# Transposes moved from TensorE to the DMA engines, loads put on one queue and the work of all engines re-ordered, in a fused cross-attention and 8-bit feed-forward kernel

## The chip, the cores and the metric

One core of one Trainium2 chip. The metric is device microseconds of one execution. The kernel before: median 81.37 us of three runs (81.00, 81.37, 83.64).

## What is computed

The reference, cut to what matters (B = 4, L = N = 256, C = 128, I = 704):

```python
def xattn(logits, features, Wq, bq, Wk, bk):
    query = einsum('bnc,dc->bnd', features, Wq) + bq
    key = einsum('bnc,dc->bnd', features, Wk) + bk
    attention = softmax(einsum('bnd,bmd->bnm', query, key), axis=-1)
    return einsum('bln,bmn->blm', logits, attention)

def qlinear(qx, scale_x, scale, W, idx, out_idx=None):
    Wr = W[:, idx]
    w_scale = max(abs(Wr), axis=1) / 448
    qw = fp8(Wr / w_scale)
    y = qx * scale_x @ (qw * w_scale).T * scale
    return y if out_idx is None else y[:, out_idx]

x = x + xattn(layernorm(x), ctx, Wq, bq, Wk, bk)
xf = layernorm(x)
qx, sx, sc = reorder_quantize(xf, up_idx)
t = silu(qlinear(qx, sx, sc, w_gate, up_idx, down_idx)) * qlinear(qx, sx, sc, w_up, up_idx, down_idx)
qt, st, sct = reorder_quantize(t, down_idx)
x = x + qlinear(qt, st, sct, w_down, down_idx)
```

## The kernel before, in words

Every engine runs one list of steps, written out by hand at the end of its block (POOL from L421, ACT from L605, DVE from L944, PE from L1272, SP from L299). An engine takes its steps strictly in that order and waits on semaphores; a step is a small function named after what it does.

The tokens form T = 8 tiles of 128 rows (two to each of the four batches); the 704 hidden columns form KC = 6 chunks of 128, the last one with 64 fresh columns. "Rounding" to the 8-bit grid is done in floating point: a magnitude grid is made from the absolute value (ACT makes the absolute value, DVE the grid), the grid is added (sum) and subtracted again (q), the subtraction nearly always on POOL.

- Loads. SP issues wqk, ctx, two of the six blocks of w_gate_up (`load_up(2)`, `load_up(3)`), x, x_t, w_down and the indices (L299 to L311); ACT issues the other four blocks of w_gate_up ahead of its own work (L605 to L608). Behind them SP has only the reload of the re-ordered down weights (L313 to L316) and the eight stores (L318 to L320).
- Attention. `project_q/k`, `scores`, `transpose_att`, `attend` on PE; `score_max`, `spread_of_z`, `residual` on DVE; `exps` and the evacuations on ACT. The layer norms' statistics are DVE's (`bn_stats`, `bn_aggr`), their powers POOL's (`rstd1_of`, `rstd2_of`).
- Gate and up weights, per block k: `peak_of_up` takes two blocks at a time (L806) and waits for both loads; then scale (ACT), grid (DVE), `add_grid_up`, `subtract_up` (POOL), `dequantise` (ACT), `transpose_up` (PE), `evac_up` (ACT), `split_up` (DVE).
- Down weights, per half j of the 256 output rows: `peak_of_down`, `absolute_down`, `grids_down`, `add_grid_down`, `subtract_down` (q_d). `transpose_down(j)` on PE (L1156) writes q_d transposed into a PSUM bank, `evac_down(j)` on ACT (L544) copies it to wdnT. Six `scatter(k)` (L336, indirect DMAs issued by POOL) write wdnT to DRAM in the order of the index; SP reads it back as wdnT_in_order.
- Hidden tiles, i = 0 to 7: `gates(i)`, `ups(i)` on PE, `silu(i)` on ACT (it needs `rowscale_of`, on POOL), `hidden(i)` on DVE (t), `peak_of_t`, `reciprocal_t`, `scales_t`, `absolute_t`, `grids_t`, `add_grid_t`, and `subtract_t(i)` on POOL (q_t). Then `transpose_t(i)` on PE (L1220), `evac_tT(i)` on ACT (L589), `down(i)` on PE (L1230), `scale_y(i)` on DVE, `add_residual(i)` on POOL or DVE, and the store. t, q_t and tT have two buffers each, y two banks. Tile 7 is cut in halves from the grid on (`grids_last`, `add_grid_last`, `subtract_last`, `transpose_last`, `evac_last`, `down_last`).
- `keep_busy(n)` on PE (L1264) is two products of zeros into a bank that nobody reads; only n = 0 waits (for all `silu`). Before the change, n = 0 and 1 stand ahead of `down(3)`, n = 2 ahead of `transpose_last(0)`, and 3 to 7 at the end of PE's list.

A last chunk of 64 columns is handled by `chunk(k)`: it takes the last 128 columns of I, so the products use the rows from P - fresh[k] on.

Of the kernel before, what the change touches and what calls it, by code (L numbers as in the profile page):

```python
# [59 lines left out]
def build(nc, x, x_t, ctx_t, wqk, w_gate_up, w_down, down_idx, out):  # L60
# [10 lines left out]
    LAST = (T - 1) % 2  # L71
    assert L == N and C == P and LT == 2 and NC == 2 and KC % 2 == 0
# [15 lines left out]
    with ExitStack() as ctx:  # L88
# [70 lines left out]
        q_d = sb("q_d", [P, NC, I], BF16)  # L159
# [14 lines left out]
        q_t = sb("q_t", [P, 2, I], BF16)  # L174
# [9 lines left out]
        wT_ps = bank_b[:, 0, :].bitcast(BF16)[:, 0:KC * P]  # L184
# [29 lines left out]
        wdT_ready = sem("wdT_ready")  # L214
# [19 lines left out]
        wdT_evac = sem("wdT_evac")  # L234
# [4 lines left out]
        tT_evac = sem("tT_evac")  # L239

# [46 lines left out]
        def _(sp):  # L287
# [11 lines left out]
            sp.dma_start(wqk_sb[:, :], wqk).then_inc(wqk_in, 16)  # L299
            sp.dma_start(ctx_sb[:, 0:HB * N], ctx_t[:, 0:HB * N]).then_inc(ctx_in[0], 16)  # L300
# [15 lines left out]
            sp.dma_start(wdnT_in_order[:, KC - 1], wdnT_order[chunk(KC - 1)]).then_inc(wdnT_in, 16)  # L316
# [7 lines left out]
        def _(pool):  # L324
# [78 lines left out]
            def subtract_t(i):  # L403
                pool.wait_ge(sum_t_done[i], 1)
                if i >= 2:
                    pool.wait_ge(tT_ready, i - 1)
                nc.gpsimd.tensor_tensor(q_t[:, i % 2], sum_t[:, i % 2], grid_t[:, i % 2], ALU.subtract)\  # L407
# [69 lines left out]
            yscale_of(4)
            yscale_of(5)
# [9 lines left out]
        def _(act):  # L488
# [895 lines left out]
```

## Time and profile before

| what | value |
|---|---|
| runs of the kernel before | 81.00, 81.37, 83.64 us; median 81.37 |
| the profiled execution | 81.17 us, of which the span of the profile is 79.4 us |
| around the span | 1.77 us |
| DVE busy in the span | 68.5 us |
| granted TensorE clock | 1.00 of full speed in every stretch that was read |

All times in the rows are counted from the start of the span. An engine's busy time is the union of its instructions; neighbours on DVE and ACT overlap by about 0.08 us, so the distance from start to start is what a step costs its engine.

### The profile page before, as it was taken

What the parts mean: (1) busy time and instruction counts of PE and PEld (TensorE: products, weight loads), DVE (VectorE), ACT (ScalarE), POOL (GpSimd) and SP (SyncE); (2) the same over time, 40 slices, a digit from 0 to 9 for tenths busy, and PEclk for the clock granted to TensorE, in tenths of its full rate; (3) what the DMA queues carried; (4) which work ended last, traced back from release to release, by engine and by line L of the source; (5) the groups of instructions that cost most, each with busy time, mean ns of one, the idle gap of its engine ahead of it and who ended that gap; (6) DMA issues with size and microseconds to landing.
All of it is one profiled execution on the core that took longest, in us unless ns stands there. A gap on an engine that the chain in (4) does not pass through costs nothing. (4 is left out here: it accounts for less than half of the span.)

```text
span 79.4 us, 1413 instructions
## 1 busy us (share of the span) xinstructions
PE 64.7 (82%) x415; PEld 51.9 (65%) x415; DVE 68.5 (86%) x176; ACT 53.1 (67%) x104; POOL 53.8 (68%) x66
## 2 busy tenths in 40 slices
PE   4928494589949896499398999979999999967896
PEld 4911360478649565375397798958888888844575
DVE  1007799999999999999999999999999999999850
ACT  0605919999989999987990856984850876744310
POOL 5000006979993999969597988999903994399950
DMA  1899999900000000000020201023000003002143
GB/s 18 260 403 398 336 393 404 323 12 0 0 0 8 8 0 0 0 0 0 0 66 0 66 0 33 17 89 113 8 0 4 0 0 132 0 0 72 64 145 124
DMA packets 5239, 6.94 MB, mean 87 GB/s; under 512 B 656, under 2 KB 3600, under 8 KB 5232
## 3 DMA queue, kind: packets, MB, share of 16 engines
q1 hardware_dynamic: 4464, 5.45, 20.2%
q10 hardware_dynamic: 576, 1.05, 3.5%
q0 software_dynamic: 192, 0.36, 1.5%
q8 instruction: 3, 0.05, 0.3%
q14 instruction: 4, 0.03, 0.1%
HBM read 5.44 MB, written 1.41 MB: 86 GB/s over the span
## 5 line engine op out<-in xcount | busy, mean ns | idle before, releaser
L407 POOL TENSOR_TENSOR q_t<-sum_t,grid_t 128x704 bf16<-128x704 f32 x7 | 10.7, 1532 | 6.0 <-DVE sum_t L905 5.9
L386 POOL TENSOR_TENSOR sum_w<-sum_w,grid_w 128x512 f32<-128x512 f32 x5 | 6.2, 1251 | 10.7 <-ACT sum_w L541 10.7
L579 ACT ACTIVATE act_g<-gate_ps,rowscale 128x704 f32<-128x704 f32 x8 | 6.8, 847 | 8.1 <-PE gate_ps L1197 8.1
L1197 PE MATMUL gate_ps<-w_hi,qxT 128*128 128x352 f32 x32 | 10.8, 339 | 1.5 <-issue 1.4
L1197 PE MATMUL up_ps<-w_hi,qxT 128*128 128x352 f32 x32 | 10.7, 337 | 0.1
L1197 PE MATMUL up_ps<-w_lo,qxT 128*128 128x352 f32 x32 | 10.3, 323 | 0.0
L1197 PE MATMUL gate_ps<-w_lo,qxT 128*128 128x352 f32 x32 | 10.2, 322 | 0.0
L810 DVE TENSOR_REDUCE peak_w<-wup_sb 128x4 f32<-128x1024 f32 x3 | 3.6, 1216 | 5.7 <-DMA wup_sb<-w_gate_up_dram 5.7
L593 ACT ACTIVATE tT<-bank_b 128x768 bf16<-128x768 bf16 x7 | 5.7, 808 | 3.7 <-PE bank_b L1227 3.7
L1140 PE MATMUL bank_c<-attT,xT 128*128 128x256 f32 x32 | 7.7, 385 | 0.2 <-DVE x L746 0.2
L340 POOL DMA_INDIRECT wdnT_order<-wdnT,idx_sb x6 | 6.4, 1061 | 1.8 <-issue 1.6
L1197 PEld LDWEIGHTS gate_ps<-w_hi,qxT 128*128 128x128 f32 x32 | 6.0, 188 | 2.1 <-issue 1.6
L875 DVE TENSOR_TENSOR t_sb<-up_ps,act_g 128x704 f32<-128x704 f32 x8 | 7.1, 887 | 0.2
L880 DVE TENSOR_REDUCE peak_t<-t_sb 128x1 f32<-128x704 f32 x8 | 7.0, 878 | 0.0
L390 POOL TENSOR_TENSOR q_w<-sum_w,grid_w 128x512 bf16<-128x512 f32 x6 | 6.9, 1161 | 0.2
L905 DVE SCALAR_TENSOR_TENSOR sum_t<-t_sb,s_t,grid_t 128x704 f32<-128x704 f32 x7 | 6.6, 952 | 0.3
L1197 PEld LDWEIGHTS up_ps<-w_hi,qxT 128*128 128x128 f32 x32 | 6.0, 188 | 0.8 <-issue 0.5
L586 ACT ACTIVATE abs_t<-t_sb 128x704 bf16<-128x704 f32 x8 | 6.3, 790 | 0.2
L1140 PEld LDWEIGHTS bank_c<-attT,xT 128*128 128x128 f32 x32 | 5.8, 190 | 1.1 <-issue 0.4
L541 ACT ACTIVATE sum_w<-wup_sb,s_w 128x256 f32<-128x256 f32 x12 | 5.3, 498 | 1.7 <-DVE s_w L756 1.7
L1178 PE MATMUL bank_a<-ident,sum_w 128*128 128x128 f32 x24 | 3.7, 278 | 3.2 <-DVE w_lo L865 3.0
L1197 PEld LDWEIGHTS gate_ps<-w_lo,qxT 128*128 128x128 f32 x32 | 6.0, 188 | 0.0
(109 smaller groups left out, 181.7 us busy)
## 6 DMA issues: line engine op xcount, KB each, us to landing
wup_sb<-w_gate_up_dram ACTq DMA_DIRECT2D x4, 256.0 KB, 5.3
xT<-x_t_dram SPq DMA_DIRECT2D x2, 512.0 KB, 8.8
x_sb<-x_dram SPq DMA_DIRECT2D x4, 256.0 KB, 9.8
out_dram<-x_sb SPq DMA_DIRECT2D x8, 128.0 KB, 1.7
wdn_sb<-w_down_dram SPq DMA_DIRECT2D x1, 704.0 KB, 9.1
ctx_sb<-ctx_t_dram SPq DMA_DIRECT2D x2, 256.0 KB, 5.5
wup_sb<-w_gate_up_dram SPq DMA_DIRECT2D x2, 256.0 KB, 5.7
wdnT_in_order<-wdnT_order SPq DMA_DIRECT2D x1, 320.0 KB, 2.9
```

What stands on the lines that cost most here:

```text
L340: nc.gpsimd.indirect_dma_start(out=wdnT_order, out_offset=bass.IndirectOffsetOnAxis(ap=idx_sb[0:fresh[k], k:k + 1], axis=0), in_=wdnT[0:fr ...
L386: nc.gpsimd.tensor_tensor(sum_w[:, k], sum_w[:, k], grid_w[:, k], ALU.add).then_inc(sum_w_done[k], 1)
L390: nc.gpsimd.tensor_tensor(q_w[:, k], sum_w[:, k], grid_w[:, k], ALU.subtract).then_inc(q_w_done, 1)
L407: nc.gpsimd.tensor_tensor(q_t[:, i % 2], sum_t[:, i % 2], grid_t[:, i % 2], ALU.subtract)\
L579: nc.scalar.activation(halves(act_g[:, i % 3]), gate_ps[:, :, 0:IH], ACT.Silu, scale=rowscale[:, i:i + 1]).then_inc(silu_done, 1)
L586: nc.scalar.activation(abs_t[:, i % 2], t_sb[:, i % 2], ACT.Abs, scale=GRID)\
L593: nc.scalar.activation(tT[:, i % 2], tT_ps, ACT.Copy).then_inc(tT_evac, 1)
L875: nc.vector.tensor_tensor(halves(t_sb[:, i % 2]), up_ps[:, :, 0:IH], halves(act_g[:, i % 3]), ALU.mult).then_inc(t_done, 1)
L880: nc.vector.tensor_reduce(peak_t[:, i:i + 1], t_sb[:, i % 2], AX_X, ALU.max, apply_absolute_value=True).then_inc(peak_t_done, 1)
L905: nc.vector.scalar_tensor_tensor(sum_t[:, j], t_sb[:, j], s_t[:, col], grid_t[:, j], ALU.mult, ALU.add)\
L1140: last = nc.tensor.matmul(xm_ps[:, j], xT[:, b, c, j * P:(j + 1) * P], attT[:, b, c], start=(c == 0), stop=(c == NC - 1))
L1197: last = nc.tensor.matmul(ps[:, h, 0:IH], qxT[:, b, c, j * P:(j + 1) * P].bitcast(F32R), w[:, c, a, h * IH:(h + 1) * IH].bitcast(F32R), st ...
```

## The change

Seven edits.

1. `transpose_down(0)` and `(1)` leave PE, and `evac_down` leaves ACT. SP issues a transposing DMA instead, from q_d to wdnT, SBUF to SBUF; q_d is padded to 768 columns, and DVE clears the padding once. `scatter(0)` waits for both DMAs.
2. `transpose_t(0)` to `(5)` and `evac_tT(0)` to `(5)` are replaced in the same way (q_t to tT). Tiles 6 and 7 still go through PE and ACT.
3. All loads are issued by SP, in a new order; ACT issues none.
4. `peak_of_up` takes one block (six instructions where there were three).
5. The chunks of q_t, tT and wdnT_in_order begin at multiples of 128 and use the first rows.
6. All five lists of steps are in a new order. `place_ident` comes behind the first scores on PE; four more products of zeros (`keep_warm(4)`) come ahead of them.
7. All eight `keep_busy` stand between `down(3)` and `transpose_t(6)`.

```diff
+    BY_DMA = 6
...
-        q_d = sb("q_d", [P, NC, I], BF16)
+        q_d = sb("q_d", [P, NC, KC * P], BF16)
...
-        q_t = sb("q_t", [P, 2, I], BF16)
+        q_t = sb("q_t", [P, 2, KC * P], BF16)
...
+            load_ctx(0)
+            load_wqk()
+            load_up(0)
+            load_up(1)
             load_up(2)
             load_up(3)
-            sp.dma_start(ctx_sb[:, HB * N:], ctx_t[:, HB * N:]).then_inc(ctx_in[1], 16)
+            load_x(0)
+            load_ctx(1)
             load_xT(0)
-            load_x(0)
...
+            load_up(4)
+            load_up(5)
+            load_down()
+            load_x(2)
+            load_x(3)
             load_x(1)
             load_xT(1)
...
+            load_idx()
+
+            def transpose_down(j):
+                if j == 0:
+                    sp.wait_ge(pad_ready, 1)
+                sp.wait_ge(q_d_done, j + 1)
+                sp.dma_start_transpose(wdnT[:, :, j * P:(j + 1) * P], q_d[:, j, :]).then_inc(wdT_in, 16)
+
+            transpose_down(0)
+            transpose_down(1)
             sp.wait_ge(wdnT_scattered, 16 * KC)
...
+            def transpose_t(i):
+                if i == 0:
+                    sp.wait_ge(q_pad_ready, 1)
+                if i >= 2:
+                    sp.wait_ge(y_ready, i - 1)
+                sp.wait_ge(q_t_done[i], 1)
+                sp.dma_start_transpose(tT[:, i % 2], q_t[:, i % 2]).then_inc(tT_in[i], 16)
+
+            transpose_t(0)
...
+            transpose_t(5)
             ov = out.rearrange("b (j p) n -> (b j) p n", p=P)
...
                     pool.wait_ge(idx_in, 16)
-                    pool.wait_ge(wdT_evac, NC)
+                    pool.wait_ge(wdT_in, 16 * NC)
...
             def subtract_t(i):
                 pool.wait_ge(sum_t_done[i], 1)
-                if i >= 2:
-                    pool.wait_ge(tT_ready, i - 1)
+                if 2 <= i < BY_DMA + 2:
+                    pool.wait_ge(tT_in[i - 2], 16)
...
             def subtract_last(h):
                 pool.wait_ge(sum_last_done, h + 1)
-                pool.wait_ge(tT_ready, T - 2)
+                pool.wait_ge(tT_in[BY_DMA - 1], 16)
...
-            def peak_of_up(p):
-                pair = slice(2 * p, 2 * p + 2)
-                dve.wait_ge(wup_in[2 * p], 16)
-                dve.wait_ge(wup_in[2 * p + 1], 16)
+            def peak_of_up(k):
+                dve.wait_ge(wup_in[k], 16)
...
             def down(i):
-                pe.wait_ge(tT_evac, i + 1)
+                if i < BY_DMA:
+                    pe.wait_ge(tT_in[i], 16)
+                else:
+                    pe.wait_ge(tT_evac, i + 1 - BY_DMA)
...
             pe.wait_ge(warm_ready, 2)
...
+            keep_warm(WARM_UP)
             project_k(0)
             project_q(0)
+            keep_warm(4)
             scores(0)
             scores(1)
+            place_ident()
...
-            down(1)
             gates(6)
             ups(6)
+            down(1)
+            down(2)
             gates(7)
-            transpose_t(3)
-            down(2)
             ups(7)
-            transpose_t(4)
+            down(3)
             keep_busy(0)
             keep_busy(1)
...
+            keep_busy(7)
+            transpose_t(6)
+            down(4)
+            down(5)
+            down(6)
+            transpose_last(0)
+            transpose_last(1)
+            down_last(0)
+            down_last(1)
```

DVE's new list near the start: `peak_of_up(0)`, `(1)`, `reciprocal_up(0)`, `scales_up(0)`, `peak_of_up(2)`, `(3)`, ..., `score_max(0)`, `peak_of_up(4)`, `(5)`, `score_max(1)`, `reciprocal_of_z(0)`, `reciprocal_up(2)`, `spread_of_z(0)`, `peak_of_down`. POOL's around the scatters: `subtract_down(0)`, `(1)`, `add_eps2(0)`, `subtract_x(0)`, `rstd2_of(0)`, `scatter(0)`, `rowscale_of(0)`, `(1)`. DVE's at the end: `hidden(6)`, `scale_y(1)`, `peak_of_t(6)`, ..., `add_grid_t(5)`, `hidden(7)`, `scale_y(2)`, `add_grid_t(6)`, `peak_of_t(7)`, `reciprocal_t(7)`, `scales_t(7)`, `grids_last(0)`, `(1)`, `add_residual(2)`, `add_grid_last(0)`, `scale_y(3)`, `scale_y(4)`, `add_grid_last(1)`, `subtract_last(1)`.

## Rows read from the trace of the kernel before

**Rows 1.** The page: busy time, share of the span and instructions of each engine.

```profile
PE 64.7 (82%) x415; PEld 51.9 (65%) x415; DVE 68.5 (86%) x176; ACT 53.1 (67%) x104; POOL 53.8 (68%) x66
```

**Rows 2.** Windows over the span: stretch, length, busy time by engine, clock, DMA.

```profile
0.00:5.89 5.89, 3.39 (x14) 3.02 (x15) 0.22 (x2) 1.49 (x2) 1.04 (x9) 1.00 0.69 226
5.89:15.00 9.11, 5.89 (x20) 3.10 (x20) 8.18 (x19) 6.45 (x17) 2.36 (x3) 1.00 1.04 381
15.00:35.00 20.00, 15.97 (x97) 12.85 (x97) 20.00 (x63) 19.31 (x48) 17.11 (x16) 1.00 0.05 14
35.00:75.00 40.00, 36.06 (x263) 30.19 (x261) 38.75 (x92) 25.20 (x39) 31.82 (x37) 1.00 0.10 30
75.00:79.40 4.40, 3.41 (x26) 2.72 (x26) 1.39 (x3) 0.60 (x2) 1.44 (x3) 1.00 0.44 149
```

**Rows 3.** Timeline of DVE, 5.8 to 16 us: start, length, line, what, idle before.

```profile
5.89 1.22 DVE L810 TENSOR_REDUCE peak_w<-wup_sb 128x4 f32<-128x1024 f32 x1 [4.89 <-DMA wup_sb<-w_gate_up_dram]
...
8.39 2.35 DVE L810 TENSOR_REDUCE peak_w<-wup_sb 128x4 f32<-128x1024 f32 x2 [0.86 <-DMA wup_sb<-w_gate_up_dram]
...
14.30 1.61 DVE L840 TENSOR_REDUCE peak_d<-wdn_sb 128x2 f32<-128x1408 f32 x1
15.83 0.17 DVE L752 RECIPROCAL rec_w<-peak_w 128x4 f32<-128x4 f32 x1
```

**Rows 4.** DMA issues: what, queue, KB each, median us from issue to landing.

```profile
x_sb<-x_dram SPq DMA_DIRECT2D x4, 256.0 KB, 9.8
out_dram<-x_sb SPq DMA_DIRECT2D x8, 128.0 KB, 1.7
wdn_sb<-w_down_dram SPq DMA_DIRECT2D x1, 704.0 KB, 9.1
ctx_sb<-ctx_t_dram SPq DMA_DIRECT2D x2, 256.0 KB, 5.5
...
wdnT_in_order<-wdnT_order SPq DMA_DIRECT2D x1, 320.0 KB, 2.9
```

**Rows 5.** Windows of the first loads, columns as in rows 2.

```profile
2.00:4.00 2.00, 2.00 (x11) 1.80 (x9) 0.00 (x0) 1.39 (x2) 0.00 (x0) 1.00 0.85 263
4.00:6.00 2.00, 0.56 (x2) 0.30 (x2) 0.10 (x1) 0.10 (x1) 0.00 (x0) 1.00 1.06 408
```

**Rows 6.** The page: ACT's copies of the transposed tiles.

```profile
L593 ACT ACTIVATE tT<-bank_b 128x768 bf16<-128x768 bf16 x7 | 5.7, 808 | 3.7 <-PE bank_b L1227 3.7
```

**Rows 7.** Timeline of POOL and ACT around the first scatter.

```profile
32.82 1.52 POOL L394 TENSOR_TENSOR q_d<-sum_d,grid_d 128x704 bf16<-128x704 f32 x1
...
37.29 0.34 POOL L373 TENSOR_TENSOR rowscale<-rstd,peak_x 128x2 f32<-128x2 f32 x2
38.34 1.19 POOL L340 DMA_INDIRECT wdnT_order<-wdnT,idx_sb  x1 [0.70 <-issue]
...
40.76 0.85 ACT L579 ACTIVATE act_g<-gate_ps,rowscale 128x704 f32<-128x704 f32 x1
```

**Rows 8.** Timeline of DVE, 63 to 77 us.

```profile
63.33 0.89 DVE L875 TENSOR_TENSOR t_sb<-up_ps,act_g 128x704 f32<-128x704 f32 x1
...
65.54 0.94 DVE L905 SCALAR_TENSOR_TENSOR sum_t<-t_sb,s_t,grid_t 128x704 f32<-128x704 f32 x1
...
72.34 0.48 DVE L936 SCALAR_TENSOR_TENSOR y_sb<-bank_c,yscale,down_scale 128x256 f32<-128x256 f32 x1
...
73.59 0.90 DVE L926 TENSOR_TENSOR q_t<-sum_t,grid_t 128x320 bf16<-128x320 f32 x1
...
76.82 0.42 DVE L941 TENSOR_TENSOR x_sb<-y_sb,x 128x256 f32<-128x256 f32 x1
```

**Rows 9.** Timeline of POOL and PE near the end.

```profile
69.54 1.52 POOL L407 TENSOR_TENSOR q_t<-sum_t,grid_t 128x704 bf16<-128x704 f32 x1 [1.46 <-DVE sum_t L905]
...
71.12 0.51 PE L1227 MATMUL bank_b<-identb,q_t 128*128 128x128 bf16 x6 [0.69 <-POOL q_t L407]
```

**Rows 10.** The chain that ended last, its last piece.

```profile
76.26 2.43 PE gate_ps L1269 x20
```

More of the change, by code:

```diff
@@ L239, in build @@
         tT_evac = sem("tT_evac")
+        tT_in = [sem(f"tT_in{i}") for i in range(BY_DMA)]
+        q_pad_ready = sem("q_pad_ready")
         dve_step = sem("dve_step")
@@ L612, in _ @@
             scale_up(0)
+            scale_up(1)
             evac_q(0)
-            scale_up(1)
             scale_up(2)
+            scale_up(3)
             exps(0)
-            scale_up(3)
+            exps(1)
             evac_k(1)
-            exps(1)
             evac_attT(0)
@@ L924, in subtract_last @@
                 dve.wait_ge(sum_last_done, h + 1)
[L925 removed]
+                dve.wait_ge(tT_in[BY_DMA - 1], 16)
                 nc.vector.tensor_tensor(q_t[:, LAST, part(h)], sum_t[:, LAST, part(h)], grid_t[:, LAST, part(h)],
@@ L942, in add_residual @@
                     .then_inc(out_ready[i], 1)
+            nc.vector.memset(q_d[:, :, I:], 0.0).then_inc(pad_ready, 1)
+            nc.vector.memset(q_t[:, :, I:], 0.0).then_inc(q_pad_ready, 1)
             nc.vector.memset(zero[:, :], 0.0).then_inc(warm_ready, 1)
@@ L1074, in _ @@
             reciprocal_t(7)
-            scale_y(3)
             scales_t(7)
             grids_last(0)
+            grids_last(1)
             add_residual(2)
             add_grid_last(0)
-            grids_last(1)
+            scale_y(3)
             scale_y(4)
@@ L1154, in transpose_qx @@
                 last.then_inc(qxT_ready, 1)
-            def transpose_down(j):
-                pe.wait_ge(q_d_done, j + 1)
-                if j:
-                    pe.wait_ge(wdT_evac, j)
-                else:
-                    pe.wait_ge(k_evac, 2)
-                for k in range(KC - 1):
-                    nc.tensor.transpose(wT_ps[:, k * P:(k + 1) * P], q_d[:, j, k * P:(k + 1) * P], identb[:, :])
-                nc.tensor.transpose(wT_ps[P - fresh[KC - 1]:, (KC - 1) * P:], q_d[:, j, (KC - 1) * P - fresh[KC - 1]:(KC - 1) * P],
-                                    identb[:, :])
-                last = nc.tensor.transpose(wT_ps[0:fresh[KC - 1], (KC - 1) * P:], q_d[:, j, (KC - 1) * P:],
-                                           identb[:, :])
-                last.then_inc(wdT_ready, 1)
             def transpose_up(k):
@@ L1251, in transpose_last @@
                 for k in range(h * KC // 2, (h + 1) * KC // 2):
-                    last = nc.tensor.transpose(tT_last_ps[h][:, k], q_t[:, LAST, chunk(k)], identb[:, :])
+                    last = nc.tensor.transpose(tT_last_ps[h][:, k], q_t[:, LAST, k * P:(k + 1) * P], identb[:, :])
                 last.then_inc(tT_last_ready, 1)
@@ L1269, in keep_busy, with keep_warm @@
                     nc.tensor.matmul(gate_ps[:, 0, 0:P], warm_w[:, :], warm_w[:, :], start=True, stop=True)
+            def keep_warm(n):
+                for _ in range(n):
+                    nc.tensor.matmul(scores_ps[0][:, 0, 0:P], warm_w[:, :], warm_w[:, :], start=True, stop=True)
             pe.wait_ge(warm_ready, 2)
-            for _ in range(WARM_UP):
-                nc.tensor.matmul(scores_ps[0][:, 0, 0:P], warm_w[:, :], warm_w[:, :], start=True, stop=True)
-            place_ident()
+            keep_warm(WARM_UP)
             project_k(0)
             project_q(0)
+            keep_warm(4)
             scores(0)
             scores(1)
+            place_ident()
             project_q(1)
```

293 lines of the change are left out of this document (135 added, 158 removed).

## The prediction, made before the changed kernel was run

> **What bounds the kernel now.** I read the page's first part, then the windows, then DVE's timeline. DVE has the most work, 68.5 of 79.4 us [rows 1], and the windows say where it is not at work [rows 2]: all of the lead but 0.22 us of 5.89; 9.11 - 8.18 = 0.93 us between 5.89 and 15; nothing between 15 and 35; 40 - 38.75 = 1.25 us between 35 and 75; and 3.0 us behind 75, most of them behind its last instruction, which ends at 76.82 + 0.42 = 77.24 [rows 8]. The last store follows it: 1.7 us from issue to landing [rows 4]. So the kernel is: wait for weights, 71 us of nearly unbroken DVE, one store. Between 15 and 35 ACT is almost as full (19.31 of 20), between 35 and 75 PE is (36.06 of 40). The sum below is made against the profiled execution, 81.17 us (79.4 and 1.77 around it); the median of the runs is 81.37, 0.2 higher.
>
> So a part of the change counts only by (a) when DVE may start, (b) the 0.93 + 1.25 us of gaps, (c) new waits, and (d) the last 14 us, where DVE, POOL, PE and ACT form one chain.
>
> **The loads (edits 3 and 4), -0.9 us.** Before, DVE's first peak starts at 5.89, and it then waits 0.86 us for the next pair at 8.39 [rows 3]. In the new order up blocks 0 and 1 lie behind ctx half 0 and wqk: 256 + 129 + 512 = 897 KB, 0.92 MB. About 0.56 MB move by 4.0 us (18 GB/s in the first two us, then 263), the other 0.36 at 408 GB/s [rows 5]: moved at 4.9. The landing comes later by about 0.7 to 1.2 us (0.7 is my estimate for block 1 before; w_down gives 1.2, below): block 1 lands at about 5.8, block 0 some 0.6 before. With one instruction a block the peaks of both are done by 6.4 instead of 7.11 (5.89 + 1.22, rows 3). From 7.11 to `peak_of_down` at 14.30 DVE has 7.2 us, 0.86 of it that wait: 6.3 us of work. To it come 0.2 for three more instruction starts (a pair costs 1.15 start to start, two singles should cost 1.2 together) and `reciprocal_up(2)`. It could reach `peak_of_down` at 6.4 + 6.5 = 12.9. But w_down does not come sooner: its place in the bytes is the same, 129 + 512 + 1536 + 512 + 256 + 704 = 3649 KB up to its end, before (both queues) and after (one). It landed at 4.35 (its issue) + 9.1 = 13.45 [rows 4]. So `peak_of_down` starts at 13.45 instead of 14.30, and with the reciprocal that is now ahead of it the lead is 0.9 us; the half us of slack covers new waits for ACT there (`exponents_up(0)` waits for two `scale_up`, `score_max(0)` for the scores behind `evac_q`). The bounds: 0 (DVE full between 15 and 35 but delayed by a late x_t, block 4 or 5, which now land at 10 to 11 us by the same bytes) and 1.5 (if w_down's landing is 0.6 sooner because one queue replaces two). ACT without its four issues starts its table load sooner; it then waits for PE's projection anyway, so nothing.
>
> **PE and ACT relieved (edits 1 and 2), -0.6 us.** ACT loses eight copies of about 0.8 us [rows 6], PE eight groups of transposes of 0.5 [rows 9]. None of it is DVE's work. Between 15 and 35 DVE has no gap, so the gain there is nothing. Between 35 and 75 the most it can give is DVE's 1.25 us of gaps [rows 2]; I take half, 0.6, because the other half are waits of DVE for its own results and for POOL, which gets no relief. Bounds 0 and 1.25.
>
> **The price of a transposing DMA, L.** Nothing in the trace transposes by DMA. From below: the store of 128 KB, SBUF to DRAM with nothing queued, 1.7 us; nearest in size: the reload of 320 KB, 2.9 us [rows 4]; the tile here is 192 KB. From above: six blocks of 128x128 one after the other at a store's 1.7 each, 10.2; the x loads, queued, took 9.8. I take L = 3.0, near the reload. Below nothing it can't be, as a data path is needed in any case.
> The Trainium skill ("VectorE: DVE Perf Modes", section "The three transpose paths") gives 1309 ns for one 128x128 bf16 transpose by DMA against 390 on TensorE; no row here shows it. If the six blocks of a tile overlapped, L would be near my 3.0; if each cost its own 1.3, L would be 7.9, an estimate from that page, and that is the slow rival below. "DMA: Bandwidth & Descriptors" (section "Latency and other measured facts") gives 261 GB/s for such transfers, 0.75 us for 192 KB, on the side of the short one.
>
> **Where L is hidden, and up to which size.** Down weights: q_d(1) is ready at 34.3 [rows 7], some 0.9 us earlier after. `scatter(0)` then stands ahead of `rowscale_of(0)` and blocks POOL until the DMA lands, at 33.4 + L. Rowscale follows at 33.4 + L + 1.2 + 0.3, and `silu(0)` wants it at 40.76 - 0.9 = 39.9. So L up to 4.9 is free; beyond, one us for one.
> Tiles: count from H, the start of `hidden(6)` (63.33 before, rows 8). Each engine's steps up to there seem uncritical: tile 0 to 2 have q_t several us ahead of their `down`. Then: `ups(6)` ends about H - 0.5, `down(1)` 0.8 later, and only then may SP issue tile 3 (y_ready): tT_in[3] at H + 0.35 + L. `subtract_t(5)` waits for it; its other input ends at H + 3.15 (65.54 + 0.94, rows 8). With 1.5 us for the subtraction, q_t(5) is ready at H + 4.65 or H + 1.85 + L, and tT_in[5] lands L later: at most H + 1.85 + 2L once L is over 2.8. `subtract_last(1)` waits for it and was at 73.59, H + 10.26 [rows 8]. So L up to 4.2 is free and beyond it every us of L costs two. With 3.0 nothing is lost here. What is queued behind these SP waits is the stores: the first goes 4 us later than before, but the last is the one that counts.
>
> **`keep_busy` (edit 7), +0.5 us.** It becomes real work in front of a chain. Twenty passes took 2.43 us at the end of the list [rows 10], 0.12 each, where only the span's last 1.5 us lay behind them; eight calls are 32 passes, 3.9 us. `down(3)` ends at H + 4.2 to H + 4.4 (`ups(7)` has to wait for `hidden(6)`, or tile 3's DMA for L = 3), so `transpose_t(6)` can't start before H + 8.2. Before it started at 71.12, H + 7.8, released by POOL's subtraction (69.54 + 1.52, rows 9). `down(4)` follows it in the list, and `scale_y(4)` on DVE, behind which `add_grid_last(1)` and `subtract_last(1)` queue, was at 72.34 [rows 8], H + 9.0; it moves to about H + 9.5. That is on the chain to the end. Bounds: 0 (PE further ahead of DVE) and 1.2 (L = 3.7). All else in the tail keeps its order, and clock windows read 1.00 throughout [rows 2]; the passes stand nearer the end, so I expect 1.00 to stay.
>
> **Nothing:** the two clears of padding run in the 5 us in which DVE waits for loads; zero rows instead of overlapping chunks don't change a product's length; `place_ident` and `keep_warm` lie in PE's wait for projections and scores.
>
> **The sum.** 81.17 - 0.9 - 0.6 + 0.5 = 80.2 us, made against the profiled execution; against the median's 81.37 that is 1.2 us or 1.4% less.
>
> **The rivals.**
> - A: lists that fit (0.25). The lead stays, all 1.25 us of gaps close, `keep_busy` costs nothing: 81.17 - 0.9 - 1.25 = 79.0. For it: PE and ACT are what DVE's gaps after 35 wait for. Against: DVE's chain peak, reciprocal, scale, grid has gaps of its own.
> - B: the lead is lost on the way (0.18). A wait in the stretch from 15 to 35, where DVE and ACT are both full, or POOL held at `scatter(0)`, takes 0.9: 81.2. For it: POOL has 17.11 of 20 us there and its order changed most.
> - C, the slow side (0.17): L is long. The place is the loop q_t, DMA, `down`, buffer free, DMA; the price is 2 us for each us of L beyond 4.2. L = 4.7 eats the gain; L = 6 gives 80.2 + 3.6 = 83.8. For it: no row shows a transposing DMA, and L enters twice. Against: the 2.9 us of the reload.
> - That the edit doesn't do what it says, SP's six transposes running one behind the other with each waiting for the last `down`, is C's mechanism as well.
>
> **How the numbers follow.** Forecast 80.2 with 0.40, its own range 79.4 to 80.9. About 2% of 81.37, 1.6 us, is what a measurement tells from no change, so faster means under 79.7, slower over 83.0. Faster: A's 0.25 less a little, and 0.14 of the forecast's lower part: 0.38. Slower: the C with L over 5.6: 0.12. Within 2%: 0.50. The range leaves out the long half of C and the best of A: 78.5 to 82.8.
>
> **What would show it.** Right: the first peak near 5.2 us; `peak_of_down` starting at about 13.4 behind a wait for w_down; transposing DMAs landing in about 3 us; `scale_y(4)` or `transpose_t(6)` released by `keep_busy`; DVE's last instruction at about 76.2. Wrong: SP or POOL waiting on tT_in, `subtract_last` released by a DMA, ACT waiting for rowscale, a clock under 1.00 in the tail, or a span shorter than 77.5.

## The result: slower by 3.5%, and where the time goes in the profile after

The changed kernel takes 84.46 us (median of 10 runs, 83.79 to 86.76) beside 81.36 for the kernel before (10 runs, 80.96 to 83.64): ratio 1.035, 95% interval [1.030, 1.041]. The prediction said 80.2, at most 82.8. Its profiled execution took 84.79 us, with a span of 82.9. One thing about the spread has to be known: apart from disturbed runs, those of a kernel in which TensorE's mean granted clock was 0.979 instead of 1.00 took 0.5 to 1.0 us longer by their medians (before, in one comparison: 81.95 against 80.93; one kernel below, `c_tiles_old`, lost only 0.2), and none of twelve runs of the changed kernel had 1.00 (0.94 to 0.98).

The page, busy time by engine, answers to [rows 1]; under it the rows of the granted clock (tenths) and of the bytes moved, in 40 slices of 2.07 us:

```profile
PE 64.7 (78%) x373; PEld 52.0 (63%) x373; DVE 70.2 (85%) x181; ACT 48.2 (58%) x96; POOL 52.0 (63%) x66
...
PEclk9999999999999999999999957999999999999997
...
GB/s 26 264 220 344 335 386 393 381 86 0 0 4 0 4 0 55 40 71 32 0 63 32 32 0 32 16 174 95 70 37 95 4 61 128 8 95 190 52 151 114
```

ACT lost 4.9 us of work and TensorE 42 instructions, as intended. DVE, the bound, got 1.7 us more. The windows, cut as in [rows 2]:

```profile
0.00:5.83 5.83, 4.64 (x15) 3.60 (x16) 0.34 (x5) 1.49 (x2) 1.05 (x9) 1.00 0.58 160
5.83:15.00 9.17, 6.06 (x24) 3.55 (x22) 8.20 (x23) 6.21 (x17) 3.21 (x3) 1.00 1.02 363
15.00:35.00 20.00, 15.52 (x90) 12.64 (x91) 19.90 (x62) 18.84 (x45) 15.16 (x16) 1.00 0.17 50
35.00:75.00 40.00, 34.38 (x219) 30.02 (x218) 37.07 (x86) 20.00 (x31) 28.36 (x34) 0.96 0.35 56
75.00:82.90 7.90, 4.07 (x32) 2.18 (x29) 4.70 (x10) 1.68 (x3) 4.16 (x5) 0.92 0.37 125
```

DVE's idle time in 35 to 75 grew from 1.25 to 2.93 us, where the change was expected to halve it. The start, DVE's timeline beside [rows 3]:

```profile
5.83 0.69 DVE L831 TENSOR_REDUCE peak_w<-wup_sb 128x2 f32<-128x512 f32 x1 [4.70 <-DMA wup_sb<-w_gate_up_dram]
7.17 0.69 DVE L831 TENSOR_REDUCE peak_w<-wup_sb 128x2 f32<-128x512 f32 x1 [0.66 <-DMA wup_sb<-w_gate_up_dram]
...
14.97 1.61 DVE L861 TENSOR_REDUCE peak_d<-wdn_sb 128x2 f32<-128x1408 f32 x1
```

The first peak is of one block and still starts only 0.06 us before the pair's did, and `peak_of_down` starts at 14.97; before it was 14.30, forecast 13.45. It does not wait for w_down, which had landed at 14.92: DVE has no idle time there, `spread_of_z` ends at 15.06. Here is the middle (start, length, engine, line, what, idle before): first POOL before, then POOL, TensorE and DVE after.

```profile
40.93 1.19 POOL L379 TENSOR_TENSOR q_x<-sum_x,grid_x 128x512 bf16<-128x512 f32 x1
```

```profile
39.78 1.20 POOL L382 DMA_INDIRECT wdnT_order<-wdnT,idx_sb  x1 [2.26 <-DVE peak_x L796]
...
44.34 0.96 POOL L382 DMA_INDIRECT wdnT_order<-wdnT,idx_sb  x1 [0.30 <-issue]
45.32 1.17 POOL L421 TENSOR_TENSOR q_x<-sum_x,grid_x 128x512 bf16<-128x512 f32 x1
...
46.85 1.15 POOL L421 TENSOR_TENSOR q_x<-sum_x,grid_x 128x512 bf16<-128x512 f32 x1
...
53.31 1.53 POOL L451 TENSOR_TENSOR q_t<-sum_t,grid_t 128x704 bf16<-128x704 f32 x1
```

```profile
46.54 0.40 PE L1178 MATMUL bank_d<-identb,q_x 128*128 128x128 bf16 x4 [1.39 <-POOL q_x L421]
48.06 0.61 PE L1178 MATMUL bank_d<-identb,q_x 128*128 128x128 bf16 x4 [1.12 <-POOL q_x L421]
...
48.87 0.49 PE L1209 MATMUL gate_ps<-w_lo,qxT 128*128 128x352 f32 x1
...
52.09 0.32 PE L1209 MATMUL up_ps<-w_lo,qxT 128*128 128x352 f32 x1
```

```profile
48.12 0.48 DVE L792 TENSOR_SCALAR grid_x<-abs_x,s_x 128x256 bf16<-128x256 bf16 x2 [0.82 <-ACT abs_x L570]
...
52.45 0.89 DVE L896 TENSOR_TENSOR t_sb<-up_ps,act_g 128x704 f32<-128x704 f32 x1 [1.38 <-PE up_ps L1209]
53.26 2.34 DVE L926 SCALAR_TENSOR_TENSOR sum_t<-t_sb,s_t,grid_t 128x704 f32<-128x704 f32 x1
55.52 0.87 DVE L901 TENSOR_REDUCE peak_t<-t_sb 128x1 f32<-128x704 f32 x1
```

Three things are to be seen. First, `scatter(0)` to `scatter(3)` stand ahead of `subtract_x(1)` on POOL, which starts at 45.32 instead of 40.93, so TensorE idles twice; and in TensorE's new list `transpose_qx(2)` stands ahead of `gates(2)`, which of the rounded x needs q_x(1) alone, so that the products for `hidden(2)` wait for q_x(2) too. DVE's two long waits in this stretch, 0.82 and 1.38 us, follow from it. Second, behind the idle time TensorE's products take 0.49 us instead of 0.32, the clock being granted at 0.50 (the lower of its two levels, 1.2 of 2.4 GHz) from 48 to 50 us. Third, `add_grid_t(1)` takes 2.34 us instead of 0.94, ending 0.76 us behind POOL's subtraction (53.31 + 1.53 = 54.84).

To compare the rest, I took the window from `hidden(0)` to the end of DVE's last instruction, of the kernel before and of the one after:

```profile
42.66:77.24 34.58, 32.15 (x237) 26.81 (x236) 32.55 (x68) 19.68 (x28) 26.97 (x32) 1.00 0.14 42
```

```profile
42.62:80.81 38.19, 32.88 (x216) 27.62 (x214) 34.14 (x69) 15.48 (x22) 27.75 (x34) 0.96 0.35 70
```

At first this looks as if nothing were lost up to 42.6. But the lists around the mark differ: in DVE's new one the peak, the reciprocal and the scales of x(3) stand behind `hidden(0)`, and `add_grid_x(2)` ahead of it. For DVE that is the same amount of work (0.95 us against 0.94 by their shortest times in these traces), but other engines are at another point. Whether the front is late can be read only where the lists behind the mark are the same; the experiments below do that.

The transposing DMAs, from the DMA view (median issue to landing) and, for the six tiles alone, the view of the tile tT (min/median/max):

```profile
tT<-q_t SPq DMA_TRANSPOSE x6, 2.8
wdnT<-q_d SPq DMA_TRANSPOSE x2, 3.6
```

```profile
DMA to landing us min/median/max: 2.7/2.8/4.8
```

The issue itself holds SP for 1.2 us.

### The profile page after: what moved, and what is told of

It is laid out like the page before. It is cut to its first block and busy times, and to the rows that moved or that the text cites. A ratio compares the mean times of both kernels' runs of the same rounds, so it can differ in the third digit from the quotient of the medians.

```text
span 82.9 us, 1325 instructions
## 1 busy us (share of the span) xinstructions
PE 64.7 (78%) x373; PEld 52.0 (63%) x373; DVE 70.2 (85%) x181; ACT 48.2 (58%) x96; POOL 52.0 (63%) x66
## 5 line engine op out<-in xcount | busy, mean ns | idle before, releaser
L1209 PE MATMUL gate_ps<-w_hi,qxT 128*128 128x352 f32 x32 | 11.6, 364 | 2.2 <-issue 2.1
L1209 PE MATMUL gate_ps<-w_lo,qxT 128*128 128x352 f32 x32 | 11.0, 344 | 0.0
L1209 PEld LDWEIGHTS gate_ps<-w_hi,qxT 128*128 128x128 f32 x32 | 6.6, 206 | 3.2 <-issue 2.5
L831 DVE TENSOR_REDUCE peak_w<-wup_sb 128x2 f32<-128x512 f32 x6 | 4.0, 683 | 5.4 <-DMA wup_sb<-w_gate_up_dram 5.4
L926 DVE SCALAR_TENSOR_TENSOR sum_t<-t_sb,s_t,grid_t 128x704 f32<-128x704 f32 x7 | 8.1, 1153 | 0.0
L1209 PEld LDWEIGHTS gate_ps<-w_lo,qxT 128*128 128x128 f32 x32 | 6.6, 206 | 0.0
L1209 PEld LDWEIGHTS up_ps<-w_lo,qxT 128*128 128x128 f32 x32 | 6.1, 189 | 0.0
L1139 PE MATMUL gate_ps<-kT,qT 128*128 128x256 f32 x16 | 4.0, 392 | 2.6 <-ACT qT L536 2.6
```

The lines of the kernel that those rows point to most:

```text
L926: nc.vector.scalar_tensor_tensor(sum_t[:, j], t_sb[:, j], s_t[:, col], grid_t[:, j], ALU.mult, ALU.add)\
L1209: last = nc.tensor.matmul(ps[:, h, 0:IH], qxT[:, b, c, j * P:(j + 1) * P].bitcast(F32R), w[:, c, a, h * IH:(h + 1) * IH].bitcast(F32R), st ...
```

## The experiments

The kernel before had medians of 81.15, 82.23, 81.99, 81.22 and 81.81 us in the five comparisons, so the medians below are not to be set side by side without it; ratios are against its runs in the same comparison.

**Undo single parts of the changed kernel: POOL's order, the queues, `keep_busy`.**

```diff
 scatter(0); rowscale_of(0); rowscale_of(1); scatter(1)
+subtract_x(1)
 scatter(2)
+subtract_x(2)
 scatter(3)
-subtract_x(1)
 add_eps2(1)
-subtract_x(2)
```

> The changed kernel with one edit: on POOL subtract_x(1) stands behind scatter(1) and subtract_x(2) behind scatter(2), instead of both behind scatter(3). Theory M (the middle): the 3.4 us were mostly lost between 46 and 56 us, where PE waited for q_x behind POOL's four scatters, TensorE's granted clock fell to 0.50 and DVE was busy for only 7.8 of 10 us. Then this edit gives back 1.5 to 2.5 us (82.0 to 83.0 by the runs' median of 84.5) and the clock reads 1.00 in 46 to 52 us. Rival F (the front): DVE's first us were the loss, and the waits in the middle would have come anyway: within 0.5 us of the changed kernel.

Measured (`a_pool_order`): 84.19 us (83.72 to 85.49), ratio 1.032 [1.020, 1.044]. The loss in 46 to 56 went (DVE 9.76 of 10 busy, clock 1.00) and came back in 56 to 66: DVE 7.43 busy, TensorE 2.62 us idle before `down(0)` for tile 0's DMA, which landed 4.4 us after its issue.

The second puts the loads back on two queues in their old order:

```diff
-load_ctx(0); load_wqk(); load_up(0); load_up(1); load_up(2); load_up(3)
+load_wqk(); load_ctx(0); load_up(2); load_up(3); load_ctx(1)   # SP
...
+load_up(0); load_up(1); load_up(5); load_up(4)                 # ACT
```

> The changed kernel with the loads as before: four up blocks issued by ACT, the rest by SP in the old order. Theory F: one queue moves the first MB slower, so peak_of_down began at 14.97 us instead of 14.30; undone, DVE's first peak starts near 4.5 us (block 0 landed at 4.4 before), peak_of_down at 13.6 to 14.3, and the time falls by 0.7 to 1.2 us. Rival: DVE has other work to fill in, the lists were made for this order, and blocks 2 and 3 now land late: within 0.5 us.

Measured (`a_two_queues`): 86.81 us, ratio 1.059 [1.047, 1.071]: slower than with one queue (DVE 5.29 us busy of 9 in 6 to 15, against 8.20 of 9.17). The first peak started early, at 3.84, but the new lists want x(0) before the last weight blocks, and with the old loads it landed at 11.37 instead of 9.50:

```profile
11.40 0.75 DVE L727 BATCH_NORM_STATS2 bn<-x_sb 128x6 f32<-128x256 f32 x2 [2.20 <-DMA x_sb<-x_dram]
```

The third puts the zero products back:

```diff
+keep_busy(0); keep_busy(1)
 down(3)
-keep_busy(0) to keep_busy(7)
 transpose_t(6)
...
+keep_busy(2)
 transpose_last(0)
...
+keep_busy(3) to keep_busy(7)
```

> The changed kernel with keep_busy where it was before (0 and 1 ahead of down(3), 2 ahead of transpose_last(0), 3 to 7 at the end). My prediction gave keep_busy ahead of transpose_t(6) a price of 0.5 us; by the trace after, transpose_t(6) started 0.1 us behind POOL's q_t(6), so the rival is that it costs nothing: within 0.3 us. If the tail's TensorE clock depends on these passes (0.90 behind 77 us), the time could rise by up to 0.5.

Measured (`a_keep_back`): 84.19, 85.62, 89.66 and 90.02 us, with mean clocks of 1.00, 0.96, 0.90 and 0.90; no ratio. With the new lists, products in the old places leave TensorE idle for 2.66 us ahead of `transpose_t(6)`, and in two of four runs the mean clock fell to 0.90, lower than in any run of the changed kernel (0.94 to 0.98). The next takes the opposite way: the DMAs (edits 1, 2 and 5), with the old lists, loads and pairs.

```diff
-transpose_down(0 and 1), transpose_t(0 to 5)    # PE
-evac_down(0 and 1), evac_tT(0 to 5)             # ACT
+transpose_down(0 and 1), transpose_t(0 to 5)    # SP, by DMA
```

> The kernel before with edits 1, 2 and 5 alone: down weights and tiles 0 to 5 transposed by DMA, the steps this removes taken out of the lists of PE and ACT, all else in the old order, loads on two queues, peaks in pairs. Theory D (the DMA itself is the loss): each transposing DMA took 2.7 to 4.8 us to land where PE and ACT took 1.4, and on the old lists, which ask for it sooner, that costs 1.5 to 4 us (83 to 85.5). Rival O (the order is the loss): the transposes by DMA fit nearly as well, 81 to 82.3.

Measured (`b_dma`): 85.44 us (83.46 to 86.01), no ratio: one run had a mean clock of 0.958 and 83.46, the other three 0.92 to 0.94 and over 85.3. So the DMAs lose time on the old lists as well. The last windows of the profile (86.01 us), 66 to 77 and from there to the end:

```profile
66.00:77.00 11.00, 8.42 (x56) 6.05 (x55) 10.35 (x21) 2.82 (x4) 8.16 (x11) 0.84 0.42 102
77.00:84.20 7.20, 6.69 (x32) 5.36 (x30) 0.91 (x2) 0.87 (x2) 0.74 (x2) 0.53 0.22 73
```

TensorE idles 1.99 us ahead of `transpose_t(6)` at 72.40; behind that its clock is 0.5, and DVE waits 2.54 us for `down_last`.

**Which edit: down weights, lists, queue, single peaks.** Each is the kernel before with one thing; `a_pe` is the changed kernel with edits 1, 2 and 5 undone: all transposes are back on TensorE, their copies on ACT, at places near their old ones.

```diff
-transpose_down(j) on PE, evac_down(j) on ACT
+sp.dma_start_transpose(wdnT[:, :, j * P:(j + 1) * P], q_d[:, j, :])
```

> The kernel before with edit 1 alone: the down weights transposed by DMA, everything else in the old order. The theory of the scatters: wdnT lands 3.5 to 4.3 us after q_d(1) instead of 2.2 to 2.4, the first scatter starts about 1.5 us later and all that POOL has behind it (subtract_x(1), rowscale) shifts: +0.5 to +1.5 us. Rival: POOL has slack there, within 0.4 us of the kernel before.

Measured (`b_dma_down`): 81.75 us, ratio 0.999 [0.993, 1.005].

```diff
 transpose_att(3)
+transpose_down(0)
...
 gates(4)
+transpose_t(0)
...
-keep_busy(7)
+keep_busy(7); transpose_t(5)
```

> The changed kernel with edits 1, 2 and 5 undone: the new lists and the new loads, but all transposes on PE and their copies on ACT, put into the new lists where their inputs are ready. If the new order and loads are the loss by themselves: 83.5 to 85. If the transposing DMAs are the loss (theory D, borne out by b_dma at 83.5 to 86): 81.0 to 82.5.

Measured (`a_pe`): 83.89 us (83.79 to 84.98), ratio 1.034 [1.024, 1.044]: without one transposing DMA, the loss is nearly whole. So the new order and loads are enough for it. It does not say that the DMAs cost nothing (on the old lists they did); the two losses do not add up in the changed kernel. The waits also stand elsewhere: DVE waits for TensorE at 60.73 (0.50 us), 68.85 (0.77), 74.49 (0.31) and 78.89 (1.36), and not at 48 and 52.

```diff
-load_up(0); load_up(1); load_up(5); load_up(4)          # ACT
...
+wqk, up0, ctx0, up1, up2, up5, up3, up4, ctx1, xT0, x0  # all on SP
```

> The kernel before with all loads issued by SP, in nearly the order in which two queues served them (wqk, up 0, ctx 0, up 1, 2, 5, 3, 4, then as before). Theory F: one queue moves the first MB slower (264 then 220 GB/s, where two moved 260 then 403), so block 1 lands 0.5 to 1.2 us later and the kernel is 0.5 to 1.2 us slower. Rival: only the order of loads counts, within 0.4 us.

Measured (`b_one_queue`): 82.84 us (81.53 to 83.37), no ratio; `peak_of_down` starts 1.0 us later (15.32), behind 0.57 and 0.68 us in which DVE waits for scores.

```diff
-peak_of_up(0)   # pair: waits for blocks 0 and 1
+peak_of_up(0)
+peak_of_up(1)
```

> The kernel before with edit 4 alone, peaks of up blocks one by one. Block 0 lands at 4.4 us, so its peak can run under block 1's load: the pair's end moves from 7.11 to about 6.5 us, peak_of_down from 14.30 towards 13.45 (w_down's landing), and the time falls by 0.3 to 0.7 us. Rival: the wait for blocks 2 and 3 takes it back, 0 to +0.2 us.

Measured (`b_singles`): 81.22 us, ratio 0.991 [0.985, 0.997]: the one edit that is worth having. First peak at 4.06 us, `peak_of_down` at 14.28. The gain does not show in this profile: its run took 81.13 us, four others at the same clock 80.39 to 80.76.

**Cut the lists in two.** The cuts stand at DVE's `add_grid_x(0)`, POOL's `scatter(1)`, ACT's `evac_up(5)`, TensorE's `ups(0)`.

```diff
 add_grid_x(0)             # a_pe up to here, with its loads
-bn_stats2(2); split_up(4); peak_of_x(1)
+peak_of_x(1); bn_stats2(2); reciprocal_x(1)   # from here the old list
...
```

> The kernel with the new order and both kinds of transpose on TensorE (83.9 us, 1.034 of the kernel before), but from each engine's first tile step on (DVE behind add_grid_x(0), POOL behind scatter(1), ACT behind evac_up(5), TensorE behind ups(0)) the lists of before. Theory T (the whole loss lies in the order of the tile steps): back to 81.0 to 81.8, ratio 0.995 to 1.005. Rival F (the front part leaves something late that shows only behind hidden(0), such as the transposed down weights or q_x(1)): it keeps at least half the loss, 82.7 or more.

Measured (`c_tiles_old`): 82.12 us, ratio 1.008 [1.003, 1.013]. From `hidden(0)` on it repeats the kernel with single peaks instruction by instruction; first that kernel, then this one:

```profile
42.64:77.20 34.56, 32.12 (x237) 26.82 (x236) 32.54 (x68) 19.68 (x28) 27.07 (x32) 1.00 0.13 42
```

```profile
43.38:77.94 34.56, 32.12 (x237) 26.84 (x236) 32.57 (x68) 19.69 (x28) 27.06 (x32) 1.00 0.14 42
```

Only here are the lists behind the mark the same: the new front with one queue is 43.38 - 42.64 = 0.74 us late, 0.44 of it already there in `peak_of_down` (14.72 against 14.28). By the runs it is more, 1.008 - 0.991 = 0.017 or 1.4 us against single peaks; against the kernel before it is 0.7 us either way (43.38 against 42.66, and 0.008). The result lies above theory T's range and well below F's.

```diff
 add_grid_x(0)             # before, with single peaks, up to here
-peak_of_x(1); bn_stats2(2); reciprocal_x(1)
+bn_stats2(2); split_up(4); peak_of_x(1)       # from here the new list
...
```

> The kernel before with single peaks (81.2 us), with the new lists of all engines from the same cuts on, and the old front and loads. Theory T: 83.5 to 84.2, ratio 1.025 to 1.035, DVE idle in 46 to 56 us. Rival F: within 1% of before.

Measured (`c_tiles_new`): 83.10 us (82.46 to 83.87), ratio 1.022 [1.010, 1.035]; against single peaks 0.031 or 2.5 us. It is just below T's range and far from F's: the larger part of the loss lies in the order of the tile part, the smaller in the front. DVE's long waits in the profile are new, and T had them in the wrong place:

```profile
59.43 0.89 DVE L873 TENSOR_TENSOR t_sb<-up_ps,act_g 128x704 f32<-128x704 f32 x1 [0.47 <-PE up_ps L1198]
...
67.55 0.89 DVE L873 TENSOR_TENSOR t_sb<-up_ps,act_g 128x704 f32<-128x704 f32 x1 [0.73 <-PE up_ps L1198]
...
73.18 0.48 DVE L934 SCALAR_TENSOR_TENSOR y_sb<-bank_c,yscale,down_scale 128x256 f32<-128x256 f32 x1 [0.30 <-PE bank_c L1242]
...
77.59 0.48 DVE L934 SCALAR_TENSOR_TENSOR y_sb<-bank_a,yscale,down_scale 128x256 f32<-128x256 f32 x1 [1.35 <-PE bank_a L1260]
```

Together 2.85 us, against 0.28 + 0.66 = 0.94 in the same window before: 1.9 more, all of it for TensorE. (This profile's `peak_of_down` started at 13.59, where other kernels with this front have 14.2 to 14.3, so its ends are not compared here.) Only TensorE's list new, and only the other three:

```diff
 ups(0)
-transpose_qx(1); gates(1); ups(1); gates(2); ups(2); transpose_qx(2)
+gates(1); ups(1); transpose_qx(1); transpose_qx(2); gates(2); ups(2)
...
```

> As before with single peaks, and only TensorE's list new behind ups(0): transpose_qx(2) ahead of gates(2), keep_busy ahead of the last transposes. Theory TP (TensorE's order holds gates(2) back until q_x(2) is there): at least half the loss, 82.5 or more, with DVE waiting over 1 us for gate products around 47 to 53 us. Rival TD (the exchange of turns between DVE and POOL costs it): under 82.0, gates(2) held back by under 0.5 us since subtract_x(2) keeps its old place on POOL.

> As before with single peaks, and the lists of DVE, POOL and ACT new behind the cuts, TensorE's old. Theory TD: 82.7 or more, with DVE's long add_grid_t (over 1.8 us) while POOL subtracts. Theory TP: under 82.0. If both this one and the one with TensorE's list alone are under 82.0, the loss needs both.

Measured (`c_pe_new`, `c_others_new`): 87.56 us, 1.070 [1.057, 1.083], and 90.75 us, 1.111 [1.096, 1.126]. Both are much worse than all four lists together (1.022): a list fits only its partners, and swapping one engine's alone says nothing about which is to blame. Neither theory of these two runs can be read from them.

**Which event inside the new order.** Both are `a_pe` with one move: POOL's `subtract_x(1)` and `(2)` as in the first experiment, and `keep_busy` back as in the third.

```diff
-scatter(3); subtract_x(1); add_eps2(1); subtract_x(2)    # d_pe_pool
+subtract_x(1); scatter(2); subtract_x(2); scatter(3); add_eps2(1)
```

> The new order with all transposes on TensorE (83.9 us, 1.034), with POOL's subtract_x(1) moved from behind scatter(3) to behind scatter(1), and subtract_x(2) to behind scatter(2). Theory Q (TensorE loses 1.1 us before transpose_qx(2) at 46.8 us waiting for q_x(2), and from 56 to 73 us is full, so that DVE waits 0.50 and 0.77 us for up products): those two waits go, 82.6 to 83.1, ratio 1.015 to 1.024. Rival R (TensorE is full there whatever came before): unchanged within 0.3 us.

Measured (`d_pe_pool`): 84.95 us, ratio 1.044 [1.032, 1.056]; theory Q falls. `hidden(2)` came 0.63 us earlier (49.92 against 50.55), but POOL is full there (12.55 of 13.4 us in 42.6 to 56), so its other steps came later, and TensorE waited 1.71 us for q_t(0) instead:

```profile
55.48 0.51 PE L1225 MATMUL bank_b<-identb,q_t 128*128 128x128 bf16 x6 [1.71 <-POOL q_t L411]
```

```diff
-keep_busy(0 to 7) in one piece      # d_pe_tail
+keep_busy(0), (1) ahead of down(3), (2) ahead of transpose_last(0), the rest last
```

> The new order with all transposes on TensorE, with the zero products of keep_busy back in their old places (eight ahead of down(3), four ahead of transpose_last, the rest behind). Theory K (32 of them in one piece hold transpose_t(5) until 73.2 us and so everything up to down_last, which DVE then waits 1.36 us for instead of 0.66): 0.5 to 0.9 us faster, 83.0 to 83.4. Rival C (they keep the clock up and nothing behind them is late): equal or slower, with a clock below 1.00 behind 70 us.

Measured (`d_pe_tail`): 83.48, 83.98, 87.10 and 87.61 us, with mean clocks of 1.00, 0.98, 0.94 and 0.94; no ratio. At a clock of 1.00 (span 81.6 against 81.9 us) it gains 0.3, less than K's 0.5 to 0.9; two runs are C, with a low clock and 3 us more. These kernels have all transposes on TensorE, so the unsteady clock of `a_keep_back` is not due to their absence alone.

**The clock.** First `b_dma` with four more calls of `keep_busy` in TensorE's idle 2 us.

```diff
+keep_busy(8); keep_busy(9); keep_busy(10); keep_busy(11)
 transpose_t(6)
```

> The old order with down weights and tiles 0 to 5 transposed by DMA (85.4 us), with 16 zero products put into TensorE's idle 2 us ahead of transpose_t(6). Theory CL (the clock falls to 0.5 behind that idle, and the half-speed tail costs down(6), keep_busy and down_last about 1.5 us): clock 1.00 up to the end, 83.6 to 84.1. Rival LA (the transfers' latency itself is the cost): 85 or more.

Measured (`d_dma_clock`): 82.96 us (82.15 to 83.40), ratio 1.017 [1.006, 1.028]. By the medians that is 2.5 us less than without, by the steadiest run of `b_dma` (83.46) only 0.5; CL holds. The same windows as for `b_dma` (the second starts at 77 in both):

```profile
66.00:77.00 11.00, 10.02 (x79) 7.74 (x78) 10.28 (x21) 3.64 (x6) 8.16 (x12) 1.00 0.42 101
77.00:81.00 4.00, 2.92 (x24) 2.40 (x21) 0.91 (x2) 0.00 (x0) 0.67 (x1) 1.00 0.41 135
```

Up to DVE's `scale_y(6)` the two traces agree within 0.07 us (76.39 and 76.45); the wait for `down_last` is 0.66 instead of 2.54. What is left of the loss is not in the tiles: `hidden(0)` is already at 43.68 (before 42.66), and from there to DVE's end it takes 34.79 us (before 34.58). Then the changed kernel with zero products ahead of `transpose_qx(1)`:

```diff
+zeros(10)       # ten products of zeros into bank_d, which transpose_qx(1) overwrites
 transpose_qx(1)
```

> The changed kernel (84.5 us, 1.035) with ten zero products on TensorE ahead of transpose_qx(1), in the idle of 1.4 us in which it waits for q_x(1). Theory CK (the half clock from 48 to 51 us holds gates(2) about 1.2 us, and hidden(2) with it): clock 1.00 there, hidden(2) at 51.3 instead of 52.45 us, 83.3 to 83.7 us, ratio 1.022 to 1.030. Rival W (hidden(2) is late through POOL's order, whatever the clock, or the time is lost again behind it): within 0.4 us of the changed kernel.

Measured (`e_after_clock`): 85.03 us (84.75 to 85.44), ratio 1.045 [1.036, 1.055]; rival W. The clock was 1.00 from 44 to 56 us, but in the profile it had already dipped once, at 40 to 44 us (behind TensorE's idle 38 to 40), and all four runs had a mean of 0.97 to 0.98. `hidden(2)` came at 53.74. So the price of the dip in the changed kernel is not isolated.

Last, two attempts at a better version: single peaks with the down weights by DMA, and single peaks with zero products where TensorE waits for `spread_of_z`.

```diff
+peak_of_up(k), one block at a time
+transpose_down(0); transpose_down(1)   # SP, DMA
```

> The old order and queues, with single peaks (0.991 alone) and the down weights transposed by DMA (0.999 alone). If both are independent: 81.1 to 81.4, ratio 0.985 to 0.995. Rival: the transfers' lateness takes the front's gain, 0.995 to 1.005.

```diff
+zeros(8)
 transpose_att(0)
```

> The kernel before with single peaks (0.991), and eight zero products on TensorE ahead of transpose_att(0), where it is idle for 0.9 to 1.9 us. Theory D (half of the runs lose 1.0 us since the clock falls at 14 to 18 us behind that idle): every run at a mean clock of 1.00, median 80.4 to 80.7, ratio 0.980 to 0.987. Rival: the dip has another cause or another place; the mean clock stays at 0.979 in half of the runs, ratio 0.990 to 0.995.

Measured (`d_best`, `e_clock`): 81.83 us, ratio 1.005 [0.9995, 1.010], and 81.52 us, ratio 0.995 [0.989, 1.001]. Both medians are above that of single peaks alone: in the first, 10 of 12 runs had a mean clock of 0.98 (the profile has 0.71 at 14 to 16 and 0.50 at 16 to 18 us, behind 1.89 us of idle TensorE; edit 1 alone had it at 38 to 42 us), in the second 3 of 13 still had it, and it is open why the others did not get quicker. The best version is the kernel before with single peaks, 0.991 [0.985, 0.997].

## Why the prediction was wrong

The window marks give the sum. DVE's last instruction ends at 77.24 before and at 80.81 after, 3.57 us later, and all of it shows behind `hidden(0)`:
- 2.0 us are longer waits of DVE: 38.19 - 34.14 = 4.05 against 34.58 - 32.55 = 2.03. The two waits at 48.12 and 52.45 make 2.2.
- 1.6 us are longer instructions for the same work: 34.14 - 32.55. Of these 1.4 are `add_grid_t(1)` alone (2.34 instead of 0.94). In `a_pe` the same item is 0.85 (33.40 - 32.55).

This says where the time shows, not which edit took it. By edits, from the ratios: front and loads 0.008 (`c_tiles_old`), the order of the tile part 0.026 more (`a_pe`, 1.034), the transposing DMAs on top of that 0.001 (1.035), each ratio with an interval of 0.005 to 0.01 either way.

**The loads, -0.9.** This step failed first. By my bytes blocks 0 and 1 were to land at 5.2 and 5.8 us; they landed at 5.80 and 7.15 (before 4.44 and 5.80), so both peaks were done at 7.86 instead of 6.4. w_down landed at 14.92 instead of 13.45. I had priced bytes and taken queue and order as free. From 4 to 6 us the changed kernel's profile moved 202 GB/s and seven more with the same loads 271 to 300, where two queues had 408 [rows 5]; one queue in nearly the old order (`b_one_queue`) moved 361, and its blocks 0 and 1 landed at 4.00 and 5.55, no later than before. So the late first blocks are the order of the loads, with ctx and wqk ahead, rather than the single queue; that is one profile. The single peaks were the good half (0.991), the rest of the front took more than they gave. The term was +0.7 instead of -0.9 (`c_tiles_old`, which has the new lists of the front too), and my bound of 0 was on the wrong side.

**PE and ACT relieved, -0.6.** The relief came (ACT -4.9 us) and bought nothing. Edit 1 alone: 0.999. With tiles 0 to 5 as well, on the old lists: 82.96, with the clock held up. DVE's gaps were not waits for what was removed: in the trace of before none of those between 35 and 75 us is longer than 0.10 us. They stand between neighbouring steps.

**The re-ordered lists, which I had at nothing.** This is the step that decided. I wrote that "each engine's steps up to there seem uncritical", having followed the semaphores only behind `hidden(6)`. `c_tiles_old` and `a_pe`, which differ in the lists of the tile part alone, price it: DVE's last instruction ends at 77.94 and 79.83, 1.9 us apart, and by the ratios it is 0.026 or 2.1 us (by `c_tiles_new` 2.5). DVE's long waits are 2.94 us against 0.94. Rival B had the right place, POOL around the scatters, but a price of 0.9 and half of the reason: `subtract_x(1)` starts at 40.93 before, at 44.06 in `a_pe` and at 45.32 in the changed kernel, so some 3.1 us come with the lists and the late front and 1.3 with the DMA. That the late subtractions are the cause is not shown: putting them back moved the wait elsewhere in both tries. Nor was `transpose_qx(2)` ahead of `gates(2)` tried alone. What is shown is that it is the order of the tile part, all four lists together.

**The transposing DMA, 3.0.** Right in size: 2.7 to 3.2 in most, and DVE never waited for one in the tail. But in each of the six kernels with all eight, two or three took 3.4 to 4.8: the second down half and one or both of the first two tiles (after: 4.3 and 4.8). In the two kernels with the down weights alone both took 2.8 to 2.9; why is open. For the down weights my sum to `scatter(0)` was short: forecast 36.4, it started at 39.78, since q_d(1) was ready at 34.6 instead of 33.4, its DMA took 4.3, and the scatter began only 0.84 behind the landing, which I had left out. ACT then waited 0.28 us for rowscale, one of my signs of being wrong. The early tiles had less room than the "several us" I saw: with POOL's order put back TensorE waited 2.62 us for tile 0. Rival C's loop in the tail never closed.
Here a page bears on it. The Trainium skill ("VectorE: DVE Perf Modes", section "The three transpose paths") gives 1309 ns for one 128x128 block; six one behind the other would be 7.9 us, an estimate from that page. The measured 2.8 for six rules that reading out.

**`keep_busy`, +0.5.** `scale_y(4)` came at 75.99 = H + 9.55 with H = 66.44, predicted H + 9.5; DVE's end was H + 14.37, before H + 13.91. The size fits by luck. `transpose_t(6)` started at 74.60, 0.12 behind POOL's subtraction of the same tile, which would have held it nearly as long. And with the products back in their old places (`a_keep_back`, H = 65.35) it started at H + 8.09 and `scale_y(4)` at H + 9.54, no earlier. DVE is not idle between H and `scale_y(4)`; its new list has one more step there, `scale_y(1)` (0.48 us). With all transposes on TensorE, moving the products back gave 0.3 us at an equal clock. What I had wrong is also their worth: I costed only what they delay; with the new lists and the products in the old places, two of four runs reached 87 us or more in both kernels.

**The clock, at nothing.** Work taken from TensorE leaves idle time, and the clock can fall behind it. `d_dma_clock` prices one such stretch of 2 us on the old lists: 2.5 us by the medians, 0.5 against the steadiest run of `b_dma`, 1.9 at DVE's end in the two profiles. In the changed kernel itself the price was not isolated.

## What to carry to other kernels

Where each engine has a hand-made list, an edit that re-orders all of them is the main term of the sum, not a detail: follow every producer and consumer through the stretch before costing what was meant to be gained. When two profiles are compared at a mark, see that the lists behind it are the same, or count what each engine has done by then. And before work is taken from TensorE, look at what its idle time will be: the clock may cost more than the engine's time was worth.

## What the runs showed that I had not expected

- DVE and POOL exclude each other in some pairs. While POOL subtracted (two f32 inputs, bf16 out), DVE's `add_grid_t` (two inputs from SBUF) took 2.34 us instead of 0.94 in the profile of the changed kernel, and ended 0.76 us behind POOL's end. With POOL's order put back it took 2.14 and ended 0.75 behind; on two queues 1.88 and 0.75; with `keep_busy` back 3.56 across two subtractions, and 0.76. Short steps can be held as well (`scales_x(3)` after: 0.52 instead of 0.15, ending 0.03 behind POOL's subtraction). What matters is how the turns lie: before, the longest such delay was 0.2 us. DVE's busy time is then partly waiting. The Trainium skill ("SBUF — State Buffer", section "Who interferes with whom") says of such pairs: a VectorE instruction with two SBUF inputs and a GpSimd one that reads SBUF take one shared port pair, and whichever issues second is blocked in full until the first is done. The four ends above agree with it. The starts agree in three; in the changed kernel DVE's start (53.26) is 0.05 ahead of the subtraction's and 0.10 behind that of a small POOL step, `rowscale`.
- A mean clock of 0.979 goes with 0.5 to 1.0 us in most kernels here, in the kernel before as well, and the dips move: from kernel to kernel the profiles have them at 14 to 18, 38 to 42, 40 to 44 or 48 to 51 us.
- The start depends on the queues and the order of the loads by more than their bytes: the first single peak began at 3.8 to 4.3 us in seven kernels with two queues and the old order, at 5.2 to 5.8 in eight with one queue and the new one.
